# A graph network's node stage streamed inside its edge phases, block by block, into a second table

## The edit

- The 25 node tiles become twelve blocks (eleven of two tiles, one of three). `DONE_AT[b]` is the group after which block b gets no more edges: the mean count of edges plus 600. In the first stage the kernel compares each group's smallest destination with that bound; if one lies below, the phases get one more pass.
- Inside every phase's loop over the groups, each engine carries out one step of a block's node work at fixed distances behind `DONE_AT[b]`. Eight steps without edges follow the last group.
- The new rows go from `node_rows` (two buffers) to the other of two tables, stored by the sync engine between its relays of gather completions. GpSimd has only gathers left.
- The sums and the degrees have one PSUM bank instead of two, `msg` two buffers instead of four; the basis of the edges is made within the first phase's loop.

```diff
-MAX_PASSES = -(-N_NODES // WIN)
+MAX_PASSES = -(-N_NODES // WIN) + 1
+BLOCK_TILES = tuple((t, t + 1) for t in range(0, TILES - 3, 2)) + ((TILES - 3, TILES - 2, TILES - 1),)
+BLOCKS = len(BLOCK_TILES)
+LATE_EDGES = 600
+DONE_AT = tuple(min(GROUPS, -(-(N_EDGES // N_NODES * P * (ts[-1] + 1) + LATE_EDGES) // GROUP)) - 1 for ts in BLOCK_TILES)
...
+                for b in range(BLOCKS):
+                    first = DONE_AT[b - 1] + 1 if b else 0
+                    dve.memset(done_below[:, first:DONE_AT[b] + 1], float(b and P * (BLOCK_TILES[b - 1][-1] + 1)))
...
+                own(dve.tensor_tensor(early[:, :], base0[:, :], done_below[:, :], ALU.is_lt))
+                own(dve.tensor_reduce(early_any[:, :], early[:, :], AX, ALU.max))
+                own(dve.tensor_tensor(passes_f[:, :], passes_f[:, :], early_any[:, :], ALU.add))
...
+                def phase(p, kind, lead, even=False):
+                    with sp.Fori(0, n_pass) as n:
+                        for g in range(GROUPS + NODE_STEPS + lead):
+                            if g < GROUPS:
+                                relay(n, p, g)
+                            for b in due(g, lead, even):
+                                store(b, kind, (p + 1) % 2)
+                        for b in range(2):
+                            last = 32 if kind == "out" and b == (BLOCKS - 1) % 2 else 16
+                            sp.wait_ge(new_dma[b], last)
+                            sp.sem_inc(new_dma[b], -last)
+                    if kind != "out":
+                        sp.sem_inc(table_ready, 1)
...
-                    for b in POOL_BATCHES:
-                        pool.wait_ge(scaled, 1)
-                        pool.sem_inc(scaled, -1)
-                        part = tiles(table_rows, b)[:, :, 0:D]
-                        pool.tensor_tensor(part, part, over_tiles(row_b_l[:, :], SIZES[b]), ALU.add).then_inc(tab_full_pool, 1)
...
+                for p in range(DEPTH + 1):
+                    gather(tables[p % 2], D)
                 gather(table2, ROW2)
-                gather(table, D)
+                gather(tables[DEPTH % 2], D)
...
+                def conv_mean(b):
+                    dve.tensor_tensor(node_mean[:, 0:size(b) * P], agg[:, block_nodes(b)], deg[:, block_nodes(b)],
+                                      ALU.mult).then_inc(mean_full, 1)
...
+                def conv_state(b, last):
+                    linear_in()
+                    own(dve.tensor_tensor(u[:, block_tiles(b), :], of_block(node_ps, b), y[:, block_tiles(b), :], ALU.add))
+                    if not last:
+                        dve.sem_inc(u_full, 1)
+                    node_statistics(b, u)
+                    node_variance(b)
...
+                def conv_rows(b, l):
+                    block_free(b)
+                    dve.wait_ge(rows_full, 1)
+                    dve.sem_inc(rows_full, -1)
+                    for k, t in enumerate(BLOCK_TILES[b]):
+                        ins = dve.scalar_tensor_tensor(node_rows[:, b % 2, k, 0:D], node_ps[:, k * P:(k + 1) * P], rstd[:, t:t + 1],
+                                                       row_b[:, l + 1, :], ALU.mult, ALU.add)
+                    ins.then_inc(tab_full, 1)
...
+                        for g in range(GROUPS + NODE_STEPS):
+                            if g < GROUPS:
+                                rows_in(g)
+                                messages(g)
+                                stage(g)
                             if g + 1 < GROUPS:
                                 take_filters(l, g + 1)
-                            if g >= 1:
-                                add_sums(g - 1)
                             if g + 2 < GROUPS:
                                 softplus_rest(g + 2)
                             if g + 1 < GROUPS:
                                 own(weighted(g + 1, c_e))
                                 dve.sem_inc(scatter_full, 1)
-                        add_sums(GROUPS - 1)
+                            if g < GROUPS:
+                                add_sums(g)
+                            for b in due(g, 0, even=True):
+                                conv_mean(b)
+                            for b in due(g - 1, 0, even=True):
+                                conv_value(b)
+                            for b in due(g - 2, 0, even=True):
+                                conv_state(b, last)
+                            for b in due(g - 3, 0, even=True):
+                                node_deviation(b)
+                                if last:
+                                    conv_out(b)
+                            if last:
+                                for b in due(g - 4, 0, even=True):
+                                    node_deviation(b)
+                                    gate_rows(b)
+                            else:
+                                for b in due(g - 4, 0, even=True):
+                                    conv_rows(b, l)
```

More of the change, by code:

```diff
@@ L70, in sem @@
             return ctx.enter_context(nc.semaphore(name))
-        table = nc.dram_tensor("table", [NPAD, D], F32, kind="Internal").ap()
+        tables = [nc.dram_tensor(f"table_{n}", [NPAD, D], F32, kind="Internal").ap() for n in range(2)]
         basis_d = nc.dram_tensor("basis_d", [P, PAIRS, 512], F32, kind="Internal").ap()
@@ L275, in cols, with table_part, size, block_tiles @@
             return slice(FIRST[b], FIRST[b] + SIZES[b])
[L277 to L287, removed]
+        def table_part(b):
+            return tables[0][FIRST[b] * P:(FIRST[b] + SIZES[b]) * P, :].rearrange("(t p) d -> p t d", p=P)
+        def size(b):
+            return len(BLOCK_TILES[b])
+        def block_tiles(b):
+            return slice(BLOCK_TILES[b][0], BLOCK_TILES[b][-1] + 1)
+        def block_nodes(b):
+            return slice(BLOCK_TILES[b][0] * P, (BLOCK_TILES[b][-1] + 1) * P)
+        def of_block(ps, b):
+            return ps[:, 0:size(b) * P].rearrange("p (k d) -> p k d", d=D)
+        def due(step, lead, even=False):
+            return [b for b in range(BLOCKS) if (DONE_AT[b] + lead + (1 if even else 0) * (DONE_AT[b] + lead & 1)) == step]
         def own_of(eng, done):
@@ L504, in _ @@
                 n_pass = sp.value_load(passes_i[0:1, 0:1], min_val=1, max_val=MAX_PASSES)
[L506 to L518, removed]
@@ L519, in _, with relay, nodes_of @@
-                sp.dma_start(out[(TILES - 1) * P:N_NODES, :], x[0:TAIL, TILES - 1, :]).then_inc(stored, 16)
-                sp.wait_ge(stored, 16 * (BATCHES + 1))
+                def relay(n, phase, g):
+                    s = g % RING
+                    uses = len(range(s, GROUPS, RING)) * CH * 16
+                    sp.wait_ge(gathers[s], n * uses + n_pass * (phase * uses) + (g // RING + 1) * CH * 16)
+                    sp.sem_inc(gathered[s], 1)
+                def nodes_of(tensor, b):
+                    first = BLOCK_TILES[b][0] * P
+                    return tensor[first:first + size(b) * P, :].rearrange("(t p) d -> p t d", p=P)
@@ new lines, in store @@
+                def store(b, kind, half):
+                    sp.wait_ge(tab_full, 1)
+                    sp.sem_inc(tab_full, -1)
+                    new, done = node_rows[:, b % 2, 0:size(b), :], new_dma[b % 2]
+                    if kind == "table":
+                        sp.dma_start(nodes_of(tables[half], b), new[:, :, 0:D]).then_inc(done, 16)
+                    elif kind == "table2":
+                        sp.dma_start(nodes_of(table2, b), new).then_inc(done, 16)
+                    elif b < BLOCKS - 1:
+                        sp.dma_start(nodes_of(out, b), new[:, :, 0:D]).then_inc(done, 16)
+                    else:
+                        t = BLOCK_TILES[b][0]
+                        sp.dma_start(out[t * P:(t + 2) * P, :].rearrange("(t p) d -> p t d", p=P), new[:, 0:2, 0:D]).then_inc(done, 16)
+                        sp.dma_start(out[(t + 2) * P:N_NODES, :], new[0:TAIL, 2, 0:D]).then_inc(done, 16)
@@ L523, in _ @@
+                phase(0, "table", 6)
+                for l in range(DEPTH - 1):
+                    phase(1 + l, "table", 6, even=True)
+                phase(DEPTH, "table2", 8, even=True)
+                phase(DEPTH + 1, "table", 5)
+                phase(DEPTH + 2, "out", 4)
             @block.gpsimd
@@ L590, in prepare_weights, with node_linear @@
                     last.then_inc(fold_ps, 1)
-                def plain_edges(degrees=False, wait_rows=True):
-                    with pe.Fori(0, n_pass):
[L594 to L609, removed]
+                def node_linear(b, weights):
+                    pe.wait_ge(agg_full, 1)
+                    pe.sem_inc(agg_full, -1)
+                    for k, t in enumerate(BLOCK_TILES[b]):
+                        to, at = node_ps[:, k * P:(k + 1) * P], agg[:, t * P:(t + 1) * P]
+                        mm = pe.transpose(to, at, ident[:, :]) if weights is None else \
```

(171 more changed lines are left out.)

738 lines of the change are left out of this document (282 added, 456 removed).

## What the kernel has to compute

```python
h = relu(layernorm(x)); x = x + segment_sum(w[:, None] * h[src], dst) @ W0.T + b0          # phase 0
h = relu(layernorm(x)); y = h
for i in range(5):                                                                         # phases 1 to 5
    W = (ssp(rbf @ fw1[i] + fb1[i]) @ fw2[i] + fb2[i]) * C[:, None]                        # per edge
    agg = segment_sum((y @ lin1_w[i])[src] * W, dst) / denom
    y = layernorm(y + ssp(agg) @ lin2_w[i] + lin2_b[i]) * ln_g[i] + ln_b[i]
x = x + y
h = relu(layernorm(x))                                                                     # phase 6
alpha = tanh((h @ w_dst)[dst] + (h @ w_src)[src] + gate_b)
x = x + segment_sum(h[src] * (alpha * d[dst] * d[src] * w)[:, None], dst)
h = relu(layernorm(x)); x = x + segment_sum(h[src], dst) @ W3.T + b3                       # phase 7
```

## Where the time went without the edit

| what | value |
|---|---|
| median of three runs | 4741.63 us |
| profiled execution, its time / its span | 4738.48 / 4736.5 us |
| mean granted TensorE clock | 0.611 |
| busy: POOL, PE, DVE, ACT | 3354.9, 2622.6, 2207.9, 1242.5 us |
| of POOL: 3328 gathers, mean 985 ns | 3277.7 us |
| POOL idle ahead of gathers, all / of it "issue" | 1189.8 / 890.4 us |

### Profiler output for the unedited kernel

How to read it: one execution, slowest core, us unless ns; L and a number is a source line. 1 busy time by engine, 2 the same in 40 slices (tenths; PEclk the granted TensorE clock), 3 DMA queues, 4 the chain that set the end, 5 groups by cost and what they waited for, 6 DMA issues and landing times. The chain is left out here.

```text
span 4736.5 us, 48355 instructions
## 1 busy us (share of the span) xinstructions
PE 2622.6 (55%) x13205; PEld 2389.6 (50%) x13205; DVE 2207.9 (47%) x4211; ACT 1242.5 (26%) x1993; POOL 3354.9 (71%) x3365
## 2 busy tenths in 40 slices
PE   2444467776566766776557776576654333323334
PEld 2334456665456655666546665565553333323333
DVE  4222265555755557555575555755555333331111
ACT  4400043332433324333243332333323000000000
POOL 5777667776677766777667776677774777747776
PEclk7555566666766666667675666767665555555555
DMA  7522122221222212222122221222211222212122
GB/s 170 144 53 53 45 67 65 65 65 44 69 64 65 65 44 67 65 65 65 44 67 65 65 65 44 64 65 65 66 45 37 53 54 53 53 47 53 53 53 59
DMA packets 193175, 297.06 MB, mean 63 GB/s; under 512 B 80863, under 2 KB 115785, under 8 KB 192893
## 3 DMA queue, kind: packets, MB, share of 16 engines
q0 software_dynamic: 106496, 219.17, 18.0%
q10 hardware_dynamic: 56902, 69.27, 5.0%
q1 hardware_dynamic: 29494, 5.35, 0.6%
HBM read 271.98 MB, written 21.57 MB: 62 GB/s over the span
## 5 line engine op out<-in xcount | busy, mean ns | idle before, releaser
L538 POOL DMA_INDIRECT rows<-table,staged_src x3328 | 3277.7, 985 | 1189.8 <-issue 890.4
L650 PE MATMUL pD<-scatter,msg 128*128 128x80 f32 x4160 | 824.4, 381 | 674.2 <-PEq L648 674.2
L650 PEld LDWEIGHTS pD<-scatter,msg 128*128 128x128 f32 x4160 | 778.5, 288 | 812.3 <-issue 812.3
L607 PE MATMUL pD<-scatter,rows 128*128 128x80 f32 x2496 | 572.9, 424 | 996.1 <-PEq L605 648.8
L607 PEld LDWEIGHTS pD<-scatter,rows 128*128 128x128 f32 x2496 | 544.3, 330 | 1023.8 <-issue 1023.8
L627 PE MATMUL pC<-fw,hidden 128*128 (+1 forms) x4160 | 907.1, 406 | 131.1 <-PEq L625 130.1
L627 PEld LDWEIGHTS pC<-fw,hidden 128*128 128x128 f32 x4160 | 858.7, 314 | 162.3 <-issue 160.4
L1121 DVE TENSOR_TENSOR msg<-msg,rows 128x512 f32<-128x512 f32 x520 | 336.5, 689 | 952.4 <-DVEq L1043 952.4
L835 ACT ACTIVATE hidden<-pA,fb_l 128x512 f32<-128x512 f32 x260 | 176.5, 679 | 1533.5 <-ACTq L899 1533.5
L1039 DVE COPY staged_src<-src_i 128x8 int32<-128x8 int32 x416 | 70.1, 169 | 771.1 <-DVEq L1047 771.1
L836 ACT ACTIVATE hidden<-hidden 128x512 f32<-128x512 f32 x520 | 327.5, 630 | 63.6 <-ACTq L788 3.3
(11 more groups left out here) (205 smaller groups left out, 1470.6 us busy)
## 6 DMA issues: line engine op xcount, KB each, us to landing
rows<-table,staged_src POOLq DMA_INDIRECT x3328
basis<-basis_d ACTq DMA_DIRECT2D x130, 256.0 KB
msg<-in_edge_weight_dram ACTq DMA_DIRECT2D x102, 128.0 KB, 3.3
table<-rows ACTq DMA_DIRECT2D x21, 384.0 KB, 3.8
basis_d<-basis ACTq DMA_DIRECT2D x26, 256.0 KB, 3.6
table<-rows ACTq DMA_DIRECT2D x7, 256.0 KB, 2.2
table<-rows ACTq DMA_DIRECT2D x7, 192.0 KB, 3.2
table<-rows ACTq DMA_DIRECT2D x3, 396.0 KB, 3.2
```

What stands on the lines that cost most here:

```text
L538: pool.indirect_dma_start(out=rows[:, s, j, 0:width], out_offset=None, in_=tab[:, :], in_offset=bass.IndirectOffsetOnAxis(ap=staged_src[:, ...
L607: mm = pe.matmul(sum_ps[g % 2], rows[:, g % RING, j, 0:D], scatter[:, g % 2, j, :], start=(j == 0), stop=(j == CH - 1))
L650: mm = pe.matmul(sum_ps[g % 2], msg_of(g, h)[:, c * D:(c + 1) * D], scatter[:, g % 2, HALF * h + c, :], start=(h == 0 and c == 0), stop=(h ...
```

## Measured

Faster: a run takes 1.8% less time than it did.

The changed kernel takes 4652.57 us (median of four runs, 4651.81 to 4655.82), against 4740.61 us before (median of four): ratio 0.9819, 95% interval 0.9806 to 0.9832. That is 88 us less, where 180 were forecast.

What follows compares the result with a forecast made beforehand. GpSimd's stream of gathers was taken to bound the kernel. Holes and tail give back 213 us, less 32 for moved VectorE work and 2 for memsets: net 180, 4560 us, 8 in 10 between 4510 and 4615.

Steps and rivals of the forecast that it cites:

- the holes: Between phases, GpSimd waits for the table: 405 us in all with the tail, of which 213 us would go.
- the tail: Behind the last gather of the kernel: some 19 us, of which 7 would go.
- After the fifth layer the hole falls to 35 us: Wait between the fifth layer and the next phase: from 82.8 us to 35, 48 saved.
- the danger for every layer: Fixed order makes VectorE, TensorE and relays wait in every block; ring runs dry, layers grow 50 us each, about 4800 us.
- The moved VectorE work beside the gathers: Inside each phase, some 40 us of VectorE work now beside gathers: charged 4 us a phase, 32 in all.
- The single PSUM bank and the ring: Inside the phases: with VectorE idle over 200 us and ten groups of ring, the single bank should hold nothing up.
- The bound on late edges: Check of the edges' order: a miss would double all phases, but 600 edges of margin are several deviations.

## Afterwards

### Why the prediction was wrong

The direction was right: the holes between phases, in which GpSimd waited for the next table, were the gain. The size was wrong by half, 180 us forecast and 88 measured; 4652.57 us lies above the range of 4510 to 4615.

**Main cause of the measured outcome.** Streaming the node stage into the phases took 186 us from the holes and the tail (404.7 before, 218.4 after), and the five layers' phases took 98 of them away again, because their gathers, which set the time, became longer: 1016 ns on average over the kernel instead of 985, 102 us in all. Of the 98, 58 stand under the two VectorE operations that build the next group's scatter matrix, which the new order of work put in the way of a gather, and 32 under the memset and the passes over all nodes that had run in the holes. The sum missed by 93 us (179 less the 86 of the profiled spans): 67 in the phases and 27 in the holes.

- *The holes: 405 us, of which about 213 go.* Measured 186. The four holes behind layers 1 to 4 fell from 53.6 to 23.1 us each, more than the 26 forecast; behind phase 0 and ahead of phase 7 they came to 21.5 and 23.4 us, against 21 and 20; the tail gave 6, where 7 were forecast.
- *After the fifth layer the hole falls to 35 us.* This missed: 68.2. Two parts: VectorE's messages for the last group began 27.4 us behind the last gather instead of 1.7, and the last block's chain from the last sums, 5.6 us behind those messages, to the next gather took 35 us by itself (from 3519.56, the end of the last sums, to 3554.71), where I had 35 for chain and sums together. With ScalarE's relu of a block put two steps later, so that it no longer blocked the next softplus, the hole fell to 45.9 us: the lag came from the fixed order in which ScalarE and VectorE wait on each other. I had named that as the danger for every layer and priced it as long phases. It happened in one layer, in the one with two layer norms and the scores in its node work, and showed up in the hole, not in the phase. The ring never ran dry.
- *The moved VectorE work beside the gathers costs 4 us a phase, 32 in all.* This is the step that failed, in its size and in its reason. Measured were 102 us on the gathers, some 20 a layer and next to nothing in the other phases. I had divided the extra POOL time of a layer (17 us) by its extra VectorE time (236 us), as if every microsecond of VectorE cost the same. What costs is a gather that begins under a VectorE operation with two inputs in SBUF: it ends about 0.8 us behind that operation, however long that is. The moved node work itself cost the gathers under 2 us in five layers, as 140 of the 156 gathers that began under it took 0.94 to 0.96 us. What cost 58 us was work that was not moved into the phases at all, the build of the next group's scatter matrix by two 128x640 operations. Before, a gather met the last 0.3 us of the first of them (1.11 us); now the second begins 0.15 us ahead of one (1.49 us). So it goes with 38 or 39 of the 52 groups in each of layers 1 to 4, and with 18 in layer 5, because the addition of the sums was moved from ahead of the pair to behind it. With that order alone put into the kernel before, nothing else moved, it took 4817.23 us, 79 more than the 4737.96 beside it, and showed the same 1.49 us. With the pair put off by two tiny copies in the changed kernel, layers 1 to 4 became 37.6 us shorter, though VectorE had more to do.
- *The passes over y.* These are four VectorE passes over all nodes that finish a layer's norm for the next layer. I had not priced them at all: three of the four had run in the hole, beside the table write. In the changed kernel each stretches one gather by about 2.5 us. With them left out (one run, 4615.3 us), layers 2 to 5 took 34.8 us less in sum.
- *The single PSUM bank and the ring hold nothing up.* Right for POOL: its pauses inside the phases stayed at the 0.3 us that it always has, so it never stood waiting for a ring slot. But the ring protects only POOL; what VectorE is behind at the end of a phase is added to the hole.
- *The bound on late edges.* It held; the gathers are 3328 as before.

Layer 2's growth of 21.7 us is accounted for gather by gather: 14.0 under the two builds, 7.2 under the passes over `y` and the memset, 0.5 under the product of the messages. That the order costs and the shift gives back is shown by the runs, and so is the price of the passes, by one run; that the moved node work itself costs next to nothing is read from the gathers that began under it, not from a run of its own.

### What to carry to other kernels

When software-issued gathers set the time, price VectorE's work against them operation by operation: look which operations a gather begins under, and how it lengthens, and not at VectorE's share of busy time. A loop that starts each round on a landing keeps step with the gathers, so a change of order of half a microsecond repeats in every round: here it cost 1.7% of a kernel, and a shift of 0.6 us gave 0.8% back in four layers. And when work is streamed into a loop in a fixed order, follow the lag of the last engine to the end of the loop: a deep ring hides it from the page until the hole behind the loop.

### What was unexpected of the hardware

The issue of a gather of 128 rows took GpSimd 0.94 us alone, 1.11 us when it began under the last 0.29 us of a VectorE operation with two SBUF inputs, 1.49 us with 0.68 us of one ahead of it, and 3.3 us with 2.5 us: it ends about 0.8 us behind the end of that operation. One that begins within a gather did nothing to it: in the five layers after, 203 products of the messages began 0.01 to 0.93 us into an undisturbed gather, and all of these took 0.94 to 0.95 us. A 2.79 us memset into SBUF did both: a gather that began under it took 2.99 us, and one that had begun 0.57 us ahead of it took 4.40 us (3554.71, with the memset at 3555.28).

In the profile after, TensorE's granted clock was 1.00 (2.4 GHz) over phase 0, against 0.52 before; that phase took 529.4 us against 530.7, so where the gathers set the time the clock didn't matter.
